# One-hot rows of a recommender tower by a three-operand VectorE instruction

**Profile.** How to read it: one execution, slowest core, us unless ns; L and a number is a source line. 1 busy time by engine, 2 the same in 40 slices (tenths; PEclk the granted TensorE clock), 3 DMA queues, 4 the chain that set the end, 5 groups by cost and what they waited for, 6 DMA issues and landing times.

```text
span 365.8 us, 12430 instructions
## 1 busy us (share of the span) xinstructions
PE 334.4 (91%) x5536; PEld 275.9 (75%) x5536; DVE 182.5 (50%) x436; ACT 178.4 (49%) x234; POOL 259.4 (71%) x265
## 2 busy tenths in 40 slices
PE   1999889698999999999999999999999999979776
PEld 0488767486887887877887878877887898858665
DVE  3599954545255635556256635465356634312121
ACT  2399731563626734383535834284535733365122
POOL 6788877777777777777777777777777777777000
PEclk9999999899999999999999999999999999999899
DMA  7979393233242233324142233334243212212000
GB/s 237 337 219 260 102 298 106 55 113 92 60 120 82 81 95 95 88 80 120 52 125 82 81 96 95 86 78 125 57 125 83 65 54 66 58 55 60 23 4 3
DMA packets 19513, 37.59 MB, mean 103 GB/s; under 512 B 5541, under 2 KB 8229, under 8 KB 19460
## 3 DMA queue, kind: packets, MB, share of 16 engines
q1 hardware_dynamic: 11268, 20.00, 18.5%
q0 software_dynamic: 8192, 16.79, 16.7%
HBM read 36.77 MB, written 0.01 MB: 101 GB/s over the span
## 4 chain that ended last, share of the span: by engine, by line
PE 57%; POOL 21%; issue 10%; DVE 5%; ACT 4%; DMA 3%; SPq 0%; DVEq 0%
PE ps_lk L572 22%; POOL rows L266 21%; PE ps_gram L598 9%; PE ps_mlp L625 5%; PE ps_zt L625 5%; PE ps_tr L583 4%; DVE onehot L301 3%; PE ps_lk L548 3%; PE ps_mlp L632 2%; PE ps_zt L632 2%; PE ps_lk L645 2%; DMA h<-in_tbl 2%; ACT xt L398 1%; DMA rows<-in_tbl,gather_ids 1%; DVE table L307 1%
## 5 line engine op out<-in xcount | busy, mean ns | idle before, releaser
L266 POOL DMA_INDIRECT rows<-in_tbl,gather_ids x256 | 258.1, 1008 | 79.2 <-issue 77.1
L301 DVE TENSOR_SCALAR onehot<-ids 128x512 fp32r<-128x512 f32 (+1 forms) x328 | 125.6, 438 | 74.9 <-PE ps_lk L572 41.0
L572 PE MATMUL ps_lk<-onehot,table 128*128 128x512 f32 (+1 forms) x704 | 155.1, 374 | 5.4 <-DVE onehot L301 3.8
L572 PEld LDWEIGHTS ps_lk<-onehot,table 128*128 128x128 f32 x704 | 120.3, 190 | 27.2 <-issue 4.2
L408 ACT COPY xt<-ps_tr 128x512 f32<-128x512 f32 x64 | 76.8, 1199 | 107.6 <-PE ps_tr L583 105.1
L598 PEld LDWEIGHTS ps_gram<-xt 128*26 128x26 f32 x4096 | 44.6, 103 | 22.4 <-issue 19.3
L598 PE MATMUL ps_gram<-xt 128*26 128x26 f32 x4096 | 53.8, 192 | 8.1 <-issue 3.4
L315 DVE STREAM_TRANSPOSE zs<-ps_gram 128x832 f32<-128x832 f32 x16 | 16.8, 1050 | 76.5 <-PE ps_gram L598 76.5
L395 ACT COPY xt<-ps_lk 128x512 f32<-128x512 f32 x35 | 42.0, 1236 | 21.0 <-issue 9.5
L583 PE MATMUL ps_tr<-ident,rows 128*128 128x128 f32 x256 | 39.5, 276 | 3.7 <-DMA rows<-in_tbl,gather_ids 2.3
L583 PEld LDWEIGHTS ps_tr<-ident,rows 128*128 128x128 f32 x256 | 30.3, 140 | 10.5 <-issue 4.5
(11 more groups left out here) (52 smaller groups left out, 140.3 us busy)
## 6 DMA issues: line engine op xcount, KB each, us to landing
ids<-in_ids_onehot SPq DMA_DIRECT2D x41, 256.0 KB
rows<-in_tbl,gather_ids POOLq DMA_INDIRECT x256
w<-in_tbl SPq DMA_DIRECT2D x6, 512.0 KB, 6.8
zt<-in_tbl SPq DMA_DIRECT2D x3, 512.0 KB, 6.6
dense_x<-in_dense SPq DMA_DIRECT2D x8, 128.0 KB
zt<-in_dense SPq DMA_DIRECT2D x8, 128.0 KB, 2.5
h<-in_tbl SPq DMA_DIRECT2D x1, 512.0 KB, 5.8
w<-in_w SPq DMA_DIRECT2D x1, 512.0 KB
```

The source lines that it names most:

```text
L266: pool.indirect_dma_start(rows[n % ROW_BUFS][:, r, :], None, t_[f"tbl_{GATHERED[r]}"], bass.IndirectOffsetOnAxis(ap=gather_ids[:, n, r:r + ...
L301: nc.vector.tensor_scalar(onehot[:, k, 0:w], ids[e % IDS][:, 0:w].bitcast(F32), float(k), None, ALU.is_equal).then_inc(s_unit, 1)
L572: m = nc.tensor.matmul(ps_lk[e % LB][:, x], table[:, i, part, k, :], onehot[:, k, x], start=(k == 0 and j == 0 and part == 0), stop=(k == ...
```

**Starting point.**

| what | value |
|---|---|
| median of 3 runs | 368.54 us (366.93 to 369.17) |
| the profiled execution's own time | 367.63 us |
| its span | 365.8 us |
| TensorE matmul busy | 334.4 us (91%) |
| VectorE busy | 182.5 us (50%) |
| GpSimd busy | 259.4 us (71%) |
| TensorE busy between 160 and 200 us | 38.95 us of 40 |
| VectorE, GpSimd busy between 160 and 200 us | 20.51 us, 30.55 us of 40 |
| granted TensorE clock between 160 and 200 us | 1.00 |
| 16 matmuls of a lookup, at 203.87 us | 3.67 us |
| eight one-hot rows on VectorE, at 207.08 us | 2.89 us |

**Task.**

```python
e = jnp.stack([tbl_f[ids[:, f]] for f in range(26)], axis=1)        # 2048 x 26 x 128
combined = jnp.concatenate([e, dense_x[:, None, :]], axis=1)        # 27 features
interact = jnp.einsum('bfd,bgd->bfg', combined, combined)
z = interact[:, TRIU_I, TRIU_J]                                     # 351 pairs
h = jnp.concatenate([z, dense_x], axis=1)
h = jnp.maximum(h @ W_top1 + b_top1, 0.0)                           # 479 -> 512
h = jnp.maximum(h @ W_top2 + b_top2, 0.0)                           # 512 -> 256
y = h @ W_top3
```

**Patch.** A column `ones` of 128 x 1 is filled with 1.0 by VectorE at the start. From step 11 on (the fourth step of chunk 1), a unit is written by `scalar_tensor_tensor`, (ids == k) * ones, with `ones` broadcast along the free axis, in place of `tensor_scalar`, ids == k. This concerns 30 of the 41 steps, 240 instructions.

```diff
+ONE_PORT = STEP0[1] + 3
...
+        ones = sb("ones", [P, 1])
...
                     w = STEPS[e][1] * P * len(STEPS[e][2])
-                    nc.vector.tensor_scalar(onehot[:, k, 0:w], ids[e % IDS][:, 0:w].bitcast(F32), float(k), None, ALU.is_equal
-                                            ).then_inc(s_unit, 1)
+                    x = ids[e % IDS][:, 0:w].bitcast(F32)
+                    if e < ONE_PORT:
+                        nc.vector.tensor_scalar(onehot[:, k, 0:w], x, float(k), None, ALU.is_equal).then_inc(s_unit, 1)
+                    else:
+                        nc.vector.scalar_tensor_tensor(onehot[:, k, 0:w], x, float(k), ones[:, :].to_broadcast([P, w]),
+                                                       ALU.is_equal, ALU.mult).then_inc(s_unit, 1)
...
             nc.vector.memset(ps_gram[:, :, :], 0.0).then_inc(s_zero, 1)
+            nc.vector.memset(ones[:, :], 1.0).then_inc(s_ones, 1)
             dve.wait_ge(s_const, 1)
             nc.vector.tensor_copy(first[:, :], first_i[:, :]).then_inc(s_first, 1)
+            dve.wait_ge(s_ones, 1)
             make_units(0)
```

More of the change, by code:

```diff
@@ L152, in build @@
         s_first = sem("s_first")
+        s_ones = sem("s_ones")
         s_from = sem("s_from")
```

**Predicted.** TensorE was taken to bound the kernel from the middle of chunk 1 to the last chunks. The sum was 368.5 + 1 (late one-hot rows) - 2 (gathers) = 367.5 us, with a range of 364.5 to 374 us.

**Effect.** New time over old: 1.0072, so slower.

The changed kernel takes 370.25 us (368.92 to 373.23, 14 runs) against 368.4 us of the kernel before measured beside it (366.93 to 371.23, 14 runs). The ratio of their runs is 1.0072, with a 95% interval of 1.0048 to 1.0096: about 2.65 us slower, inside the range of 364.5 to 374 us and on the other side of 368.5 us from the forecast.

A forecast was written before the change was run, and what follows sets the result against it.

The forecast's parts named there:

- an instruction would take about 0.70 us: VectorE's three-operand form for 512 elements, scaled from 429 ns for 256; some 0.26 us more for each of 240 instructions.
- eight rows would take 5.0 us: Eight one-hot rows on VectorE take about 5.0 us in place of 2.9, against a 3.7 us lookup on TensorE.
- VectorE had room in the mean: VectorE, busy 182 of 366 us, has room for 62 us more work.
- TensorE bounds this part: From mid chunk 1 to the last chunks TensorE is the limit, busy 38.95 of 40 us between 160 and 200 us.
- the tight place is the fifth lookup of a chunk: A chunk's fourth and fifth lookups stand almost back to back; the second half of the rows arrives just in time.
- The strongest way to the slow side: New form holds GpSimd up, 0.2 us more on half of 180 gathers, ending about 382 us; slower by over 1%: 0.21.
- the gain of 2 us from the gathers: Changed part's gathers gain about 11 us if not held up; only TensorE's 2 us wait on rows reaches the end.
- 0 to 0.5 us a chunk, 1 us in all, for late units: At a chunk's fourth and fifth lookups, allowance for TensorE waiting on the second half of the one-hot rows.

**Why the prediction was wrong.**

**The main cause.** The change costs about 2.65 us (ratio 1.0072, 1.0048 to 1.0096), and most of it hangs on slower one-hot rows that arrive too late at one place in each chunk. Where the fifth lookup follows the fourth almost at once, TensorE waits in its middle for units five to eight together, and it now stood still there for 0.57 us in each of five chunks, 2.85 us. With the compare put back in those five steps alone, 40 instructions of 240, the ratio fell to 1.0022 (0.9994 to 1.0051). With all 240 instructions slow and only TensorE's wait there split in two, the five stalls vanished from the trace, at 3.77 us for a lookup in place of 4.32, and TensorE's middle stretch (fourth lookup of chunk 2 to last lookup of chunk 7) was 201.4 us, as long as before (201.7), against 204.1 us in the changed kernel; that kernel's time, 1.0042 (1.0013 to 1.0072), can be told neither from the changed kernel's nor from that with the compare back. With the split wait and the compare also put back in the one step in which TensorE was already waiting, it was 1.002 (0.9995 to 1.0044). What is not shown is that the five stalls alone make the cost: the kernel before with the new form in those five steps only took 1.0009 (0.9981 to 1.0037).

**What held.** That an instruction would take about 0.70 us, scaled from a three-operand one of 256 elements: it took 697 ns. That eight rows would take 5.0 us: 4.98. That VectorE had room in the mean: it rose from 182.5 to 236.1 us busy of 367 without becoming the limit. That TensorE bounds this part, and that the tight place is the fifth lookup of a chunk. The strongest way to the slow side, gathers held up until the end moves to 382 us, did not come, as the prediction held more likely: the last gather started at 336.9 us in the changed kernel, at 338.3 us before.

**The step that failed first: the gain of 2 us from the gathers.** The prediction let the gathers run free of VectorE, 0.06 us x 180 = 11 us sooner, and took off the end the 2 us for which TensorE had waited for gathered rows. That wait could not be saved. Its two parts in the kernel before (TensorE's timeline; start us, us, idle time before in brackets) are these:

```profile
55.30 0.63 PE L583 MATMUL ps_tr<-ident,rows 128*128 128x128 f32 x4 [1.95 <-DMA rows<-in_tbl,gather_ids]
...
157.45 0.63 PE L583 MATMUL ps_tr<-ident,rows 128*128 128x128 f32 x4 [0.32 <-DMA rows<-in_tbl,gather_ids]
```

The wait of 1.95 us ends at 55.30 us, and the first instruction of the new form starts at 69.03 us: only 0.32 us of waiting lay behind the change. The 11 us did not come either. The 178 gathers from 110 us on were together 7.5 us above their undisturbed 944 ns before, which is all that could be gained there, and 5.9 us above it after. The trace's summary of these gathers, before and after (duration in ns, min/median/max):

```profile
L266 POOL DMA_INDIRECT rows<-in_tbl,gather_ids x178: 940/944/1203, 109.8 to 338.3; - x178
```

```profile
L269 POOL DMA_INDIRECT rows<-in_tbl,gather_ids x178: 940/944/1470, 110.0 to 336.9; - x178
```

Fewer are held up, 22 over 980 ns in place of 48, but the longest for longer. Three of the changed kernel's, beside runs of the new form (start us, us):

```profile
125.50 1.46 POOL L269 DMA_INDIRECT rows<-in_tbl,gather_ids  x1 [0.30 <-issue]
143.61 1.44 POOL L269 DMA_INDIRECT rows<-in_tbl,gather_ids  x1 [0.30 <-issue]
...
167.10 1.47 POOL L269 DMA_INDIRECT rows<-in_tbl,gather_ids  x1 [0.30 <-issue]
```

The Trainium skill, "SBUF — State Buffer", section "Who interferes with whom", says that a VectorE instruction in a two-port mode shuts GpSimd out of the shared ports, and that one with two SBUF inputs contends with GpSimd's reads alone. The trace agrees that gathers beside either form can take longer (up to 1.20 us beside the compare, 1.47 us beside the new form), but not all do: of the 88 gathers beside a compare 48 took over 980 ns, of the 115 beside the new form 20. Which port a gather waited for no run here tells: a variant with the ones outside SBUF was not run. TensorE waited for gathered rows 2.3 us before and 2.6 us after, all of the latter ahead of the change.

**The step that was too small: 0 to 0.5 us a chunk, 1 us in all, for late units.** It measured 0.57 us in each of five chunks. The prediction took the second half of the units as there "just in time", from the lengths of eight rows (5.0 us) and of a lookup (3.7 us), without the time at which VectorE starts on them. The trace of before already had it: in chunk 4 the fourth lookup began at 199.62 us and VectorE's next eight rows at 200.93, 1.31 us later, as in the changed kernel (200.71 and 202.02). So the eighth unit is done 1.31 + 4.98 = 6.29 us after the start of the fourth lookup. TensorE waits for all of units five to eight before its first weight load for the fifth, and its weight loads stood still from 207.05 - 0.66 = 206.39 us on, 5.68 us after that start. The 0.6 us between the two, less the pause of about 0.05 us that weight loads have between them anyway, are the stall.

**What was not seen.** The first step with the new form, the fourth lookup of chunk 1, finds TensorE idle. It had to wait for the first four units there in the kernel before too (3.38 us), so every delay of theirs is paid in full. Four units took 2.63 us in place of 1.78, and the wait grew to 4.22 us, 0.84 us more. With this step back on the compare the wait was 3.0 us.

**What stays open.** The two costs sum to 2.85 + 0.85 = 3.7 us, the time rose by 2.65 us. Part seems to come back in the pair products, which were 0.9 to 1.4 us shorter in the three traces with stalls of 0.57 us than in that of before and 3.6 us shorter where each wait was 2.5 us longer; but traces without stalls spread from 34.5 to 36.2 us there, and no run isolates it. With the new form in the five steps alone the kernel measured only 1.0009 (0.9981 to 1.0037) with all five stalls in its trace, less than they explain. The granted clock does not explain it. Over 104 executions of six kernels, 1% less clock went with about 1.5 us more span; set to equal clock by this estimate, the changed kernel is 3.0 us above the kernel before (within 0.8), the one with the compare back in the five steps 0.1 us, the one with the split wait 1.3 us, the one with the split wait and the later start 0.5 us, and the one with the new form in the five steps alone 0.9 us (each within 0.6; 95% intervals). So the slow rows of the five steps seem to cost more beside the other slow rows than without them, and why is open. That long waits at this place are not simply swallowed is shown by the kernel in which TensorE waits for all eight units there: 13.5 us slower (1.0322 to 1.0409), partly by the clock.

**What to carry to other kernels.**

An engine that is busy half the time can still be too slow in one place: take the closest pair of uses in the schedule, start from the row in which the producer really begins, and compare when it will be done with when the consumer asks; its share of the span does not tell this. Where one wait covers several units, the last unit of the batch sets the time; splitting the wait took the stalls away without making the producer any faster. A gain that another engine would get is worth at most the time for which the bounding engine waits for it, and only the waits behind the place where the change begins count.

**What the runs showed of the hardware.**

- Indirect DMAs on GpSimd can take longer to issue beside the fp32 compare with a constant and beside the form with two SBUF operands. From 110 us on, a gather that overlapped a compare took 1029 ns in the mean (88 gathers, longest 1203), one that overlapped the new form 992 ns (115 gathers, longest 1470), and one without VectorE beside it 944 ns.
- After a wait of TensorE that was about 2.5 us longer, in a busy stretch, three lookups of five ran at a mean granted clock of 0.68 to 0.69, so partly at the lower of the two levels, 1.2 GHz, and took 5.33 us in place of 3.75; two ran at 1.00 after the same wait. Behind the stalls of 0.57 us the lookups' matmuls kept their length. A wait can so cost more than its own length. The wait ahead of the fourth lookup of chunk 1 shows it too: between 69 and 80 us the mean granted clock was 0.84 in the kernel before and in the changed kernel, and 0.69 in the second profile of the changed kernel.
- Such stretches at the lower level also make runs of one kernel differ. A short chain near the end (16 matmuls of 128 columns) took 3.66 us in the profile of before, where the window around it shows a granted clock of 0.72, and 2.05 us in that of the changed kernel, at 1.00. The two profiled executions therefore differ by only 1.4 us at the end, while the blocks up to there were 3.0 us apart:

```profile
342.00:348.00 6.00, 4.62 (x23) 4.19 (x23) 0.32 (x2) 1.53 (x5) 0.00 (x0) 0.72 0.00 0
```

```profile
343.00:349.00 6.00, 4.16 (x29) 3.35 (x27) 1.43 (x6) 1.19 (x4) 0.00 (x0) 1.00 0.00 0
```
